# A decoder's self-attention stage in another order on all five engines, with half of its first normalisation on VectorE

### What does this kernel compute?

```python
x = x + _L0_attn_ref(_layernorm(x), WQ, WK, WV)                  # banded self-attention, one head
x = x + _L0_xattn_ref(_layernorm(x), ctx_1024, ctx_1024, mask,   # 16 heads over 1444 context rows a batch
                      W_Q, b_Q, W_K, b_K, W_V, b_V, W_out, b_out)
x = x + _L0_ffn_ref(_layernorm(x), ...)                          # 16 experts of which 2 a token, and a shared one

# self-attention
score = einsum('bqd,bkd->bqk', q, k) / sqrt(D) * band            # the band multiplies, it does not mask out
out   = einsum('bqk,bkd->bqd', softmax(score), v)
# cross-attention
scores = where(mask, -10000, (Q @ K^T) / sqrt(64))
out    = (softmax(scores) @ V) @ W_out.T + b_out
```

### What does the change do?

Nothing is computed otherwise, but for the first normalisation of the first two batches of each chunk, which VectorE makes as (x - mean) * rstd. The loads of W_Q, W_K, W_out and W_V are issued by SyncE and not by ScalarE. The copies of `v`, `turn_w` and `square` out of PSUM move from ScalarE to VectorE. Exponentials stand ahead of `uw` and the `A` products in the lists of ScalarE and TensorE, and the side products come in another order. The first two tiles of cross-attention's mask are loaded while the self-attention stage runs, and cross-attention's first mask copy and context load stand later in SyncE's list. The diff, cut (arguments, semaphores and repeated parts left out):

```diff
 def sync_order():
-    out = [(-1.0, "n2", 0, 0), (-0.9, "copy", 1, 0)]
+    out = [(-1.0, "n2", 0, 0), (period_at(first, 0, 0.12), "copy", 1, 0)]
...
-        out += [(period_at(first, b, (t - 1.5) / NT), "mask", b, t) for t in range(NT)]
+        out += [(period_at(first, b, (t - 1.5) / NT), "mask", b, t) for t in range(NT)
+                if b or t >= MSLOTS]
...
-            out.append((period_at(first, b, 0.04), "nat", b + 1, 0))
+            out.append((period_at(first, b, 0.04 if b else 0.16), "nat", b + 1, 0))

-SIDE = (["turn_w", "bias", "square"] + [f"v{c}" for c in range(NC)] + ["uw", "A0", "A1", "uwT", "A2", "A3",
-        "wo0", "wo1", "ctx0", "const", "ctx1"] + [f"q{h}" for h in range(4)] + ["ctx2"]
-        + [f"q{h}" for h in range(4, 8)] + ["VO0"] + [f"q{h}" for h in range(8, 12)] + ["VO1"]
-        + [f"q{h}" for h in range(12, 16)] + ["VO2", "VO3"])
+SIDE = (["turn_w", "bias", "square"] + [f"v{c}" for c in range(NC)] + ["uw", "A0", "A1", "uwT", "A2", "A3",
+        "ctx0", "wo0", "ctx1", "wo1", "ctx2", "const"] + [f"q{h}" for h in range(12)] + ["VO0"]
+        + [f"q{h}" for h in range(12, 16)] + ["VO1", "VO2", "VO3"])

 # SyncE
+                for t, w in ((wQ[:, :, :], W_Q), (wK[:, :, 0:D], W_K)):
+                    sp.dma_start(t, w.rearrange("(t p) d -> p t d", p=128)).then_inc(wQK_in, 16)
+                sp.dma_start(wo[:, :], W_out).then_inc(wo_in, 16)
                 sp.wait_ge(const_filled, NAT)
                 load_ctx(sp, nat, ctx_in[0], nat_in)
+                sp.dma_start(wV[:, :, :], W_V.rearrange("(t p) d -> p t d", p=128)).then_inc(wo_in, 16)
...
+                sp.wait_ge(mask_copied, 48)
+                for t in range(MSLOTS):
+                    sp.dma_start(masks[t][:, :], mask_dram[0, t * 128 % S:t * 128 % S + 128, :]).then_inc(mask_in[t], 16)

 # ScalarE
                 act.dma_start(wsv[:, :], wv_s).then_inc(wsv_in, 16)
-                for t, w in ((wQ[:, :, :], W_Q), (wK[:, :, 0:D], W_K)):
-                    act.dma_start(t, w.rearrange("(t p) d -> p t d", p=128)).then_inc(wQK_in, 16)
-                act.dma_start(wo[:, :], W_out).then_inc(wo_in, 16)
-                act.dma_start(wV[:, :, :], W_V.rearrange("(t p) d -> p t d", p=128)).then_inc(wo_in, 16)
                 act.dma_start(bo[:, :], b_out.rearrange("(a d) -> a d", a=1)).then_inc(wo_in, 16)
...
                 root(0, 0)
-                normalise(0, 0)
+                normalise(0, 0, second_half(0))
                 root(1, 1)
-                normalise(1, 1)
                 copy_xT(0)
-                copy_side("turn_w", wT[:, :, :], side("turn_w", width=2 * D, a=2)).then_inc(done("turn_w"), 1)
+                normalise(1, 1, second_half(1))
...
                 copy_y(1)
-                copy_v(0)
                 copy_xT(3)
                 copy_y(2)
-                copy_v(1)
+                exp(0)
                 copy_y(3)
-                copy_v(2)
-                copy_v(3)
-                copy_side("uw", uwT[:, :], side("uw", H, 2 * D + 1)).then_inc(done("uw"), 1)
-                copy_A(0)
-                exp(0)
-                copy_A(1)
                 exp(1)
                 copy_pT(0)
                 exp(2)
                 copy_pT(1)
-                copy_A(2)
-                exp(3)
-                copy_pT(2)
-                copy_A(3)
-                copy_pT(3)
-                for n in range(2):
-                    copy_side(f"wo{n}", ...)
-                root(0, NC)
-                normalise(0, NC)
-                root(1, NC + 1)
-                upper_ctx(0)
-                normalise(1, NC + 1)
+                copy_side("uw", uwT[:, :], side("uw", H, 2 * D + 1)).then_inc(done("uw"), 1)
+                exp(3)
+                copy_A(0)
+                copy_pT(2)
+                copy_A(1)
+                copy_pT(3)
+                root(0, NC)
+                normalise(0, NC, whole(0))
+                root(1, NC + 1)
+                copy_A(2)
+                normalise(1, NC + 1, whole(1))
                 upper_n2(0)
...
 # VectorE
+                def first_half(c):
+                    dve.wait_ge(shift_ready, c + 1)
+                    for b in range(c * CB, c * CB + CB // 2):
+                        last = dve.tensor_scalar(nrm[:, b, :], xt[:, b, :], mv[:, b, 0:1], rstd[:, b:b + 1],
+                                                 ALU.subtract, ALU.mult)
+                    last.then_inc(half_normed, 1)
...
+                copy_v(0)
                 soften(0)
+                copy_v(1)
                 soften(1)
+                copy_v(2)
                 soften(2)
+                copy_v(3)
+                soften(3)
+                add(0)
+                statistics(0)
+                add(1)
+                statistics(1)
                 dve.wait_ge(side_ready, AT["uwT"] + 1)
...
-                soften(3)
-                add(0)
-                statistics(0)
-                add(1)
-                statistics(1)
                 scales(0, NC)

 # TensorE
                 scores(3)
+                turn_p(0)

                 begin("uw")
...
+                turn_p(1)
+                outputs(0)
                 fold_A(0)
-                turn_p(0)
+                turn_p(2)
+                outputs(1)
                 fold_A(1)
-                outputs(0)
-                turn_p(1)
+                turn_p(3)
                 begin("uwT")
...
+                outputs(2)
                 fold_A(2)
-                outputs(1)
-                turn_p(2)
+                outputs(3)
                 fold_A(3)
-                outputs(2)
-                turn_p(3)
+                pe.wait_ge(nat_in, 64)
+                turn_ctx(0)
+                turn_n(0)
                 pe.wait_ge(wo_in, 48)
                 turn_wo(0)
-                outputs(3)
+                turn_ctx(1)
+                turn_n(1)
                 turn_wo(1)
...
```

More of the change, by code:

```diff
@@ L274, in decoder @@
             nat_in = attentions.enter_context(nc.semaphore("nat_in"))
+            masks = [held(f"mask{i}", [128, SK], U8) for i in range(MSLOTS)]
+            mask_in = [attentions.enter_context(nc.semaphore(f"mask_in{i}")) for i in range(MSLOTS)]
             mask_copied = attentions.enter_context(nc.semaphore("mask_copied"))
@@ L277, in decoder @@
                            banks, ident, A_hi, A_lo, VO, u, c_all, signs, qh, ql, ctx0, ctxT0,
-                           x1_dram, n2hi_dram, n2lo_dram, c_dram, mask, mask_dram, mask_copied,
+                           x1_dram, n2hi_dram, n2lo_dram, c_dram, mask, mask_dram, mask_copied, masks, mask_in,
                            ctx_in, nat, nat_in, xs_dram, xs_zeroed)
-            cross_attention(nc, ctx_in, mask, mask_dram, mask_copied, banks, ident, A_hi, A_lo, VO, u, c_all, signs,
+            cross_attention(nc, ctx_in, mask, mask_dram, mask_copied, masks, mask_in, banks, ident, A_hi, A_lo, VO, u, c_all, signs,
                             qh, ql, ctx0, ctxT0, x1_dram, n2hi_dram, n2lo_dram, q_dram, x2_dram, nat, nat_in)
@@ L367, in self_attention @@
         var_ready, std_ready, shift_ready, normed = sem("var_ready"), sem("std_ready"), sem("shift_ready"), sem("normed")
+        half_normed = sem("half_normed")
         xT_ready, xT_copied = sem("xT_ready"), sem("xT_copied")
@@ L524, in split_A @@
                                        A_hi[:, every_other(n), :].bitcast(F32), ALU.subtract).then_inc(A_split, 1)
+                pool.tensor_copy(bVrep[:, :, :], bT[:, H:3 * H // 2].unsqueeze(2).to_broadcast([128, H // 2, S]))\
+                    .then_inc(biases_made, 1)
                 for n in range(4):
                     split_A(n)
-                pool.tensor_copy(bVrep[:, :, :], bT[:, H:3 * H // 2].unsqueeze(2).to_broadcast([128, H // 2, S]))\
-                    .then_inc(biases_made, 1)
                 pool.wait_ge(nat_in, 64)
@@ L541, in _ @@
                 for c in range(NC):
-                    pool.wait_ge(normed, NB + (c + 1) * CB)
+                    pool.wait_ge(normed, NB // 2 + (c + 1) * CB)
                     pool.tensor_tensor(chunk(xt, c), chunk(xt, c),
@@ L562, in root, with normalise @@
                     act.activation(std[:, c * CB:(c + 1) * CB], var[:, c * CB:(c + 1) * CB], ACT.Sqrt).then_inc(std_ready, 1)
-                def normalise(c, n):
+                def normalise(c, n, batches):
                     act.wait_ge(shift_ready, n + 1)
@@ L567, in normalise @@
                         act.wait_ge(added, c + 1)
-                    for b in range(c * CB, (c + 1) * CB):
+                    for b in batches:
                         act.activation(nrm[:, b, :], xt[:, b, :], ACT.Identity, bias=shift[:, b:b + 1],
@@ L582, in copy_y @@
                     act.copy(yT[:, cols(c)], bank(c, width=CB * S)).then_inc(y_copied, 1)
-                def copy_v(c):
-                    copy_side(f"v{c}", chunk(v, c), side(f"v{c}", S, a=CB)).then_inc(done(f"v{c}"), 1)
                 def exp(c):
```

(160 more changed lines are left out.)

### What did one profiled run look like?

One profiled execution on the slowest core, in us unless ns is written; L12 is line 12 of the kernel. 1 busy time (PEld: TensorE's weight loads), 2 busy tenths in 40 slices (PEclk: granted clock), 3 DMA queues, 4 the chain that ended last, 5 costly groups with the idle time before them and its releaser, 6 DMA issues. The chain is left out here.

```text
span 1512.0 us, 28828 instructions
## 1 busy us (share of the span) xinstructions
PE 1404.4 (93%) x10194; PEld 1353.9 (90%) x10194; DVE 1055.1 (70%) x2503; ACT 880.3 (58%) x1649; POOL 890.0 (59%) x969
## 2 busy tenths in 40 slices
PE   5679999999999999999999999999999999946795
PEld 4569999999999999999999999999999999845685
DVE  2457777777777777777777777777777777669565
ACT  4546666666666666666666656566666566526453
POOL 1427665656566666666666666666666665316564
PEclk9679999999999999999999999999999999958898
DMA  5052424141414151514141413141413121025222
GB/s 183 6 142 77 125 71 141 50 133 47 136 43 139 40 152 38 143 40 139 43 134 48 138 44 117 44 118 43 122 38 121 31 79 30 6 78 154 80 63 91
DMA packets 161236, 131.04 MB, mean 87 GB/s; under 512 B 75861, under 2 KB 155046, under 8 KB 160582
## 3 DMA queue, kind: packets, MB, share of 16 engines
q1 hardware_dynamic: 154788, 122.52, 28.6%
q0 software_dynamic: 2112, 4.29, 0.8%
q10 hardware_dynamic: 4194, 2.39, 0.6%
HBM read 95.28 MB, written 39.06 MB: 89 GB/s over the span
## 5 line engine op out<-in xcount | busy, mean ns | idle before, releaser
L1239 ACT CAST pT_hi<-banks 128x512 fp32r<-128x512 f32 (+1 forms) x672 | 358.8, 539 | 411.3 <-PE banks L1392 402.7
L1296 DVE TENSOR_TENSOR pT_lo<-banks,pT_hi 128x512 fp32r<-128x512 f32 (+1 forms) x576 | 356.5, 626 | 241.5 <-ACT pT_hi L1239 238.2
L1183 POOL TENSOR_SCALAR probs<-probs,row_inv 128x1408 f32<-128x1408 f32 x192 | 278.6, 1451 | 301.7 <-DVE row_inv L1342 299.9
L1392 PE MATMUL banks<-ident,probs 128*128 128x128 f32 (+1 forms) x2304 | 365.0, 274 | 4.0 <-POOL probs L1185 2.4
L1176 POOL TENSOR_SCALAR bias<-mask,c_all 128x1444 f32<-128x1444 uint8 (+1 forms) x208 | 306.7, 1474 | 100.9 <-DVE nmax L1284 70.7
L1423 PE MATMUL banks<-pT_hi,ctx_hi 128*128 128x256 f32 (+1 forms) x1056 | 325.5, 308 | 5.2 <-DVE ctxT_lo L1316 5.2
L1230 ACT ACTIVATE probs<-probs,nmax 128x1448 f32<-128x1448 f32 x192 | 289.7, 1509 | 27.7 <-DVE nmax L1284 27.4
L1423 PE MATMUL banks<-pT_hi,ctx_lo 128*128 128x256 f32 (+1 forms) x1056 | 301.6, 286 | 0.0
L1423 PE MATMUL banks<-pT_lo,ctx_hi 128*128 128x256 f32 (+1 forms) x1056 | 300.8, 285 | 0.0
L1392 PEld LDWEIGHTS banks<-ident,probs 128*128 128x128 f32 (+1 forms) x2304 | 270.9, 140 | 14.9 <-DVE pT_lo L1296 4.7
L1374 PE MATMUL banks<-ctxT_hi,qh 128*128 128x362 f32 (+1 forms) x832 | 239.8, 369 | 3.7 <-PEq L412 2.7
(11 more groups left out here) (318 smaller groups left out, 1988.7 us busy)
## 6 DMA issues: line engine op xcount, KB each, us to landing
mask<-mask_dram SPq DMA_DIRECT2D x192, 180.5 KB, 2.4
q_dram<-stage SPq DMA_DIRECT2D x96, 200.0 KB, 3.0
nat<-in_ctx SPq DMA_DIRECT2D x16, 704.0 KB
qh<-q_dram SPq DMA_DIRECT2D x14, 800.0 KB, 5.1
ql<-q_dram SPq DMA_DIRECT2D x14, 800.0 KB, 6.9
mask_dram<-in_mask_BxSxS_bk SPq DMA_DIRECT2D x32, 141.0 KB, 2.6
up_raw<-in_L_ffn_W SPq DMA_DIRECT2D x32, 128.0 KB
q_dram<-stage SPq DMA_DIRECT2D x32, 100.0 KB, 2.0
```

The costliest lines, as they stand in the source:

```text
L1183: pool.tensor_scalar(prob(j)[0:n, 0:FIRST], prob(j)[0:n, 0:FIRST], rinv[0:n, s:s + 1], 1.0, ALU.mult, ALU.mult)
L1239: act.copy(pT_hi[tslot(b, j)][:, 0:w], banks[:, T_BANK + j % 2, 0:w]).then_inc(turned_hi, 1)
L1296: dve.tensor_tensor(p_lo, turn, p_hi.bitcast(F32), ALU.subtract).then_inc(turned_lo, 1)
L1392: last = pe.transpose(banks[0:m, T_BANK + j % 2, at_col:at_col + 128], prob(t)[:, c0:c0 + m], ident[:, :])
```

### How long did it take before?

| | |
|---|---|
| time, median of 3 runs | 1513.04 us (1510.12 to 1514.06) |
| time of the profiled execution | 1513.72 us |
| span of its trace | 1512.0 us |
| busy share of the span | PE 93%, PEld 90%, DVE 70%, ACT 58%, POOL 59% |
| first matmul of the self-attention stage | 13.65 us |
| first matmul of cross-attention | 97.11 us |

### What was expected?

The prediction saw self-attention, 97 of 1512 us, as a chain of engines waiting for each other, none full, all ahead of cross-attention. 24 us there plus 2 us at cross-attention made 26 off: 1487 us, range 1477 to 1498.

### What happened to the run time?

New time over old: 0.9837, so faster.

The kernel after takes 1487.41 us (median of 4 runs, 1485.42 to 1487.89) against 1511.58 us for the kernel before, timed beside it (1509.40 to 1514.06). The ratio is 0.9837, 95% interval 0.9817 to 0.9857: 24 us less.

What follows compares the result with a forecast made beforehand.

Steps and rivals of the forecast that it cites:

- Head of the stage: Start of self-attention: four loads handed to SyncE and the halved normalisation let ScalarE start sooner, 5 us off.
- Exponentials: Middle of self-attention: exponentials ahead of the weight products give back 11.5 us between first minima and first exponential.
- Second normalisation's table load: End of the self-attention middle: load at 35 to 40 instead of 59.93 us, some 22 us, head included.
- From that table load to the stage's end: Last part of self-attention: queries at the lower clock set the pace, 0 to 4 us gained, end near 73.
- Cross-attention's head: Start of cross-attention: first bias waited 2.37 us for its mask, now loaded earlier, 2 us off.
- The way to the other side: Self-attention: denser SyncE list delays x and weights, TensorE's lower clock lasts through folds and queries, 1518 us; slower 0.02.

### Why was the prediction right in size and not in all its steps?

The total was forecast at 1487 us and measured at 1487.41; that it came within 1 us is in part luck, as errors of 2 to 4 us either way cancelled. The main cause is the order of the middle: exponentials ahead of the weight products in ScalarE's and TensorE's lists. With only that order put back in the kernel after, the self-attention stage lost 13.05 us of the 25.3 us it had gained, and the kernel took 1503.13 us. It works in two ways: ScalarE and TensorE wait less for each other, some 7.4 us, and TensorE, busy from 20 to 40 us without a gap, keeps its clock at 1.00 there, some 5.6 us (both by adding unused matmuls in its waits, with which the stage in the late order ended at 79.28 and not at 84.89 us; in the new order it ended at 71.84). The four loads moved to SyncE bring 3.4 us of the stage by themselves, in the kernel before. The remaining 8.8 us (25.3 less 13.05 less 3.4) belong to the rest of the change, VectorE's copies and list and the order of the side products among it, and were not taken apart. The traces only show where they lie, between the kernel before with the loads moved and the kernel after with the old middle: 1.3 us ahead of the first exponential (34.05 and 32.77), 3.4 from there to the second normalisation's table load (22.5 and 19.1) and 4.2 behind it (37.2 and 33.1). Of the 3.4, 2.6 are the copies of W_out, which in the first of the two stand on ScalarE between the last turned probabilities (53.86) and the table load (56.51), and in the second behind the load.

Point by point:

- Head of the stage, 5 us off by fewer DMA issues on ScalarE and the halved normalisation. The size was right: the first root started 5.2 us earlier, and the first minima stood 5.1 us earlier (21.13 against 26.25). But the loads alone brought 3.7 of that, and the halved normalisation nothing: with it whole on ScalarE again the first exponential started at 23.18 against 23.65 us, and the kernel took 1489.15 us, within the noise. This term failed: it counted ScalarE's shorter calls without asking what TensorE's next product waits for, VectorE's copy of `square`. Where the other 1.4 us came from no run shows; the copies out of PSUM that moved to VectorE, which the forecast did not price, were not put back.
- Exponentials, 11.5 us given back because the minima exist that much earlier. Measured 9.0: they still stand 2.5 us behind their minima, 1.28 of it the table load, which moved with them. The Trainium skill, page "ScalarE: Activation LUTs", section "What ACT_TABLE_LOAD costs", gives about 1.28 us for the load and about 1.38 us for a drain, 2.66 us together. This trace agrees with the load and not with the sum: the copy before it ends at 22.34, the load starts at 22.36 and the exponential at 23.65 us, so the measured price of the switch is 1.3 us.
- Second normalisation's table load at 35 to 40 us, some 22 us earlier, the head and the exponentials included. Measured 36.46, 23.5 us earlier. Right in size, but the account was short: of the 22, 5.5 were left for the stretch from the first exponential to this load, and it became 9.4 us shorter (12.8 against 22.2). The forecast priced the waits alone. The clock appeared in the prediction only for the second half; in the middle of the kernel before, from 40 to 50 us at 0.50, it cost 5 to 7 us (unused matmuls put there alone made the kernel before 7.7 us faster), and that made up for the exponentials, put 2.5 us too high.
- From that table load to the stage's end, 0 to 4 us gained, with queries paced by the lower clock. Measured 1.8 us (35.4 against 37.2). The pace was wrong: the queries ran at a granted clock of 1.00 from 50 to 60 us, a 200-column product in 0.28 us against 0.41 in the first queries before. VectorE and ScalarE were the fuller engines of the stretch before it (8.35 and 7.66 of 10 us from 40 to 50, TensorE 6.43), and the eight microseconds from the last store of row constants to the end stayed (8.4).
- Cross-attention's head, 2 us off by loading its first masks earlier. This step failed: the first bias starts 2.3 us earlier after the stage's end, but the fifth waits 3.40 us for its mask and starts 20.2 us after it, against 19.7 before. With the early masks taken out again a single run took 1486.67 us, no more than with them. The transfer that came earlier here won nothing, as a later one of the same queue came no sooner.
- The way to the other side, weights late behind SyncE's denser list, did not come: `uw` began at 26.86 us, right behind the first turned probabilities, without a wait for its weights, the folds ran at 1.16 us and the queries at a clock of 1.00.

### What carries over to other kernels?

In a stage where no engine is full, look at what each list does between a value's birth and its use: moving the critical engine's own step ahead of side products was worth nearly four times as much here as taking four loads off that engine (13.05 us of the stage lost when the first was undone, 3.4 won by the second alone). A gap in TensorE's work has two prices, the wait itself and the slower matmuls behind it; where a gap can't be closed, a few unused matmuls in it can pay (0.9949 here). Before splitting an operation over two engines, check which of them the next consumer waits for.

### What did the runs show of the hardware?

TensorE's clock went from 1.00 to 0.50 at waits of about 3.6 us in a chain of small products. In the kernel before it fell during the wait of 3.56 us for the first exponentials (0.85 from 36 to 38, 0.50 from 38 to 39 us). In the kernel after with the exponentials late again it fell just behind the wait of 3.55 us (1.00 from 34 to 35, 0.67 from 35 to 36, 0.50 from 36 to 37 us). With unused matmuls in these waits it stayed at 1.00. In the low state the same eight matmuls of a fold took 2.07 and not 1.16 us. The Trainium skill, page "TensorE: Matmul & The Clock Gate", section "What's actually happening", has the clock at 1.2 or 2.4 GHz only, by how busy the engine has been. The rows agree in the two levels, 0.50 and 1.00; values between them stand in windows in which the clock changed.

With the exponentials late the clock did not rise from 40 to 50 us, though TensorE was busy for 10.00 of those 10 us by the profile; it rose only between 62 and 63 us. Why is not shown: the profile's busy time counts pipelined matmuls whose ends are modelled, so it may hide gaps.
